# One-hots of a tile by two broadcast comparisons, pair numbers multiplied in by ScalarE, and the router's scores lowered for all tiles at once

## What was changed

In both orders, the eight `tensor_scalar` comparisons of a tile become two `tensor_tensor` comparisons over broadcast operands, without the pair's number. ScalarE multiplies the four one-hots of the tile by the pair's numbers into a third pair of buffers, `tile_number`, and TensorE reads that. ScalarE runs this for order 0 ahead of its lifts, and for order 1 between them. Both orders now share the same one-hot buffers. In the router, ScalarE copies the four scores and the negated largest one from `top8`, per tile; VectorE's per-tile subtraction becomes one over all tiles behind the loop. ScalarE's exponentials now also wait for `mark`.

```diff
@@ -1076,6 +1076,11 @@
 
                 def tile(g, b):
                     t = 2 * g + b
+                    act.wait_ge(top, t + 1)
+                    act.activation(one(shift[:, tiles(t), :]), top8[:, b, :, 0], ACT.Copy, scale=-1.0).then_inc(shifted, 1)
+                    act.activation(m.w4[:, tiles(t), :, :].rearrange("q a r k -> q (a r) k"), top8[:, b, :, 0:4], ACT.Copy)\
+                        .then_inc(less, 1)
+                    act.wait_ge(mark, t + 1)
                     for r in range(2):
                         act.wait_ge(shifted, t + 1)
                         act.wait_ge(exp_done, 4 * g)
...
 
                 over_tiles(act, tile)
 
-                act.wait_ge(less, TILES)
+                act.wait_ge(lowered, 1)
                 act.activation(m.w4[:, :, :, :], m.w4[:, :, :, :], ACT.Exp).then_inc(e4, 1)
...
@@ -1109,15 +1114,12 @@
                     ins.then_inc(index, 1)
                     dve.tensor_copy(four[:, b, :, 0:4], top8[:, b, :, 0:4]).then_inc(four_set, 1)
 
-                    dve.tensor_tensor(m.w4[:, tiles(t), :, :].rearrange("q a r k -> q (a r) k"), top8[:, b, :, 0:4],
-                                      top8[:, b, :, 0:1].broadcast_to([P, 2, 4]), ALU.subtract).then_inc(less, 1)
                     dve.wait_ge(four_set, t + 2).then_inc(passed, 1)
 
                     for r in range(2):
                         ins = dve.match_replace(marked[:, r, :], four[:, b, r, :], m.bank[2 * b + r][:, 0:P], HIGHEST)
                     ins.then_inc(mark, 1)
 
-                    dve.tensor_scalar(one(shift[:, tiles(t), :]), top8[:, b, :, 0], -1.0, None, ALU.mult).then_inc(shifted, 1)
                     dve.wait_ge(index, t + 1)
                     dve.tensor_copy(m.index4[:, tiles(t), :, :].rearrange("q a r k -> q (a r) k"),
                                     index8[:, b, :, 0:4])
...
                 over_tiles(dve, tile)
 
-
+                dve.wait_ge(less, TILES)
+                dve.wait_ge(shifted, TILES)
+                dve.tensor_tensor(m.w4[:, :, :, :], m.w4[:, :, :, :], shift[:, :, :].unsqueeze(3).broadcast_to([P, TILES, 2, 4]),
+                                  ALU.add).then_inc(lowered, 1)
                 dve.wait_ge(e4, 1)
                 dve.reduce_sum(sum4[:, :, :], m.w4[:, :, :, :], AX.X).then_inc(dsum, 1)
                 dve.wait_ge(dsum, 1)
...
@@ -1198,8 +1203,7 @@
         self.lo = sb(f"lo{r}", [P, GROUP, 4])
         self.begun = area(2 * STEPS).rearrange("q (a n) -> q a n", a=2)
         self.rule = area(STEPS)
-        self.row_hot = area(2 * 4 * P).rearrange("q (b k n) -> q b k n", b=2, k=4)
-        self.tile_hot = area(2 * 4 * SLOT_TILES).rearrange("q (b k n) -> q b k n", b=2, k=4)
+        self.row_hot, self.tile_hot, self.tile_number = hots
...
@@ -1251,11 +1255,11 @@
                 t = g * GROUP + j
                 if t >= 2:
                     dve.wait_ge(self.placed, t - 1)
-                for k in range(4):
-                    dve.tensor_scalar(self.row_hot[:, t % 2, k, :], m.iota[:, 1:P + 1], self.lo[:, j, k:k + 1], None,
-                                      ALU.is_equal)
-                    ins = dve.tensor_scalar(self.tile_hot[:, t % 2, k, :], m.iota[:, 0:SLOT_TILES],
-                                            self.hi[:, j, k:k + 1], m.pair_id[:, t, k:k + 1], ALU.is_equal, ALU.mult)
+                dve.tensor_tensor(self.row_hot[:, t % 2, :, :], m.iota[:, 1:P + 1].unsqueeze(1).broadcast_to([P, 4, P]),
+                                  self.lo[:, j, :].unsqueeze(2).broadcast_to([P, 4, P]), ALU.is_equal)
+                ins = dve.tensor_tensor(self.tile_hot[:, t % 2, :, :],
+                                        m.iota[:, 0:SLOT_TILES].unsqueeze(1).broadcast_to([P, 4, SLOT_TILES]),
+                                        self.hi[:, j, :].unsqueeze(2).broadcast_to([P, 4, SLOT_TILES]), ALU.is_equal)
                 ins.then_inc(self.hot, 1)
...
@@ -1288,11 +1292,22 @@
         pe.transpose(m.bank[self.BANKS[t % GROUP]][:, 0:P], m.cum[self.r][:, t * P:(t + 1) * P], m.ident[:, :])\
             .then_inc(self.turned, 1)
 
+    def number(self, act, t):
+
+        m = self.m
+        act.wait_ge(self.hot, t + 1)
+        if t >= 2:
+            act.wait_ge(self.placed, t - 1)
+        for k in range(4):
+            ins = act.activation(self.tile_number[:, t % 2, k, :], self.tile_hot[:, t % 2, k, :], ACT.Copy,
+                                 scale=m.pair_id[:, t, k:k + 1])
+        ins.then_inc(self.numbered, 1)
+
     def place(self, pe, t):
         m = self.m
-        pe.wait_ge(self.hot, t + 1)
+        pe.wait_ge(self.numbered, t + 1)
         for k in range(4):
-            mm = pe.matmul(m.bank[7][:, P:P + SLOT_TILES], self.row_hot[:, t % 2, k, :], self.tile_hot[:, t % 2, k, :],
+            mm = pe.matmul(m.bank[7][:, P:P + SLOT_TILES], self.row_hot[:, t % 2, k, :], self.tile_number[:, t % 2, k, :],
                            start=(t == 0 and k == 0), stop=(t == TILES - 1 and k == 3))
         mm.then_inc(self.placed, 1)
...
     cleared, reordered = p.sem("feat_cleared"), p.sem("feat_reordered")
     with ExitStack() as mem:
         sb = lambda n, shape, dt=F32: mem.enter_context(nc.sbuf_tensor("order_" + n, shape, dt))
-        order = [SlotOrder(p, m, r, area, sb) for r in range(2)]
+        hots = [area(2 * 4 * n).rearrange("q (b k n) -> q b k n", b=2, k=4) for n in (P, SLOT_TILES, SLOT_TILES)]
+        order = [SlotOrder(p, m, r, area, sb, hots) for r in range(2)]
         windows = Windows(nc, p, m, 0, "feat", m.xn_rows, a["L0_ffn_f_know"], m.fk_parts, 2, DH, 1, NEURONS,
                           m.wide, m.tail[:, :].rearrange("q (o n) -> q o n", o=1), order[0].stepped)
...
@@ -1572,8 +1588,12 @@
 
             @block.scalar
             def _(act):
+                for t in range(TILES):
+                    order[0].number(act, t)
                 for t in range(SLOT_TILES):
                     windows.lift(act, t)
+                    if t % 2 == 0 and 0 <= t // 2 - GROUP < TILES:
+                        order[1].number(act, t // 2 - GROUP)
                 for t in range(SLOT_TILES):
                     windows.lift_back(act, t)
                 sums.load(act, range(1, TURNS, 2))
```

More of the change, by code:

```diff
@@ L1010, in route @@
 def route(nc, p, m):
-    (z_ready, z_out, logits_ready, top, index, shifted, exp_done, mark, four_set, hot, hot_turned, hot_out, less, e4, dsum,
+    (z_ready, z_out, logits_ready, top, index, shifted, exp_done, mark, four_set, hot, hot_turned, hot_out, less, lowered, e4, dsum,
      denom, inverse, passed) = [p.sem("route_" + n) for n in (
          "z_ready", "z_out", "logits_ready", "top", "index", "shifted", "exp_done", "mark", "four_set", "hot",
-         "hot_turned", "hot_out", "less", "e4", "dsum", "denom", "inverse", "passed")]
+         "hot_turned", "hot_out", "less", "lowered", "e4", "dsum", "denom", "inverse", "passed")]
     N = PADDED // 8
@@ L1178, with __init__ @@
     BANKS = (2, 3, 4, 5, 6)
-    def __init__(self, p, m, r, area, sb):
+    def __init__(self, p, m, r, area, sb, hots):
         self.m, self.r = m, r
         (self.cleared, self.counted, self.step, self.incl_ready, self.masked, self.turned, self.zmax, self.split,
-         self.hot, self.placed, self.table_read, self.begun_ready, self.steps_ready, self.stepped, self.listed, self.spread, self.before_ready,
+         self.hot, self.numbered, self.placed, self.table_read, self.begun_ready, self.steps_ready, self.stepped, self.listed, self.spread, self.before_ready,
          self.found) = [
             p.sem(f"order{r}_" + n) for n in (
-                "cleared", "counted", "step", "incl_ready", "masked", "turned", "zmax", "split", "hot", "placed",
+                "cleared", "counted", "step", "incl_ready", "masked", "turned", "zmax", "split", "hot", "numbered", "placed",
                 "table_read", "begun_ready", "steps_ready", "stepped", "listed", "spread", "before_ready", "found")]
```

## The program it belongs to

```python
logits_fk = jnp.einsum('bsd,nd->bsn', x @ W_fk + b_fk, emb_fk_n)
logits_rk = jnp.einsum('bsd,nd->bsn', x @ W_rk + b_rk, emb_rk_n)
w_fk, _ = topk_sparsify(jax.nn.softmax(logits_fk, axis=-1), K)   # K = 4 of 128, divided by their sum
w_rk, _ = topk_sparsify(jax.nn.softmax(logits_rk, axis=-1), K)
h   = einsum('bsnr,bsn->bsr', einsum('bsd,ndr->bsnr', x, f_know), w_fk)
out = einsum('bsnd,bsn->bsd', einsum('bsr,nrd->bsnd', h, r_know), w_rk)
```

## Baseline

| | us |
|---|---|
| median of 3 runs | 1724.48 (1719.64 to 1744.41) |
| the profiled execution | 1723.72 |
| its span in the trace | 1721.9 |
| TensorE busy | 1182.3 (69%) |
| VectorE busy | 973.5 (57%) |
| ScalarE busy | 413.5 (24%) |
| GpSimd busy | 700.8 (41%) |

### Its profile

The page is one execution under the profiler, slowest core; times in us unless marked ns, Lnnn a source line. Parts: engine busy times, 40 slices in busy tenths (PEclk is TensorE's granted clock), DMA queues, the critical chain, the costliest instruction groups (busy, mean ns, idle before and its releaser), DMA issues. The chain is left out here.

```text
span 1721.9 us, 29236 instructions
## 1 busy us (share of the span) xinstructions
PE 1182.3 (69%) x8244; PEld 913.1 (53%) x8244; DVE 973.5 (57%) x4696; ACT 413.5 (24%) x1176; POOL 700.8 (41%) x744
## 2 busy tenths in 40 slices
PE   7998976546467878607767733867787877108997
PEld 6865763335366878506667731434444466105765
DVE  5843555888685333253334429469999954722321
ACT  2343223400122222102222211424333312001121
POOL 1210040000766377617767751057777640060221
PEclk9998987566588887758888875968667666558999
DMA  9002001000224655464446636100000000052330
GB/s 279 11 1 76 2 4 54 0 1 2 77 71 118 170 169 170 134 207 131 133 136 187 184 96 200 37 1 2 2 2 2 2 1 1 0 189 84 92 103 10
DMA packets 118917, 135.16 MB, mean 78 GB/s; under 512 B 19532, under 2 KB 100094, under 8 KB 118772
## 3 DMA queue, kind: packets, MB, share of 16 engines
q1 hardware_dynamic: 95092, 91.25, 18.4%
q0 software_dynamic: 18416, 36.75, 7.1%
q10 hardware_dynamic: 5264, 5.39, 1.0%
HBM read 102.95 MB, written 31.43 MB: 78 GB/s over the span
## 5 line engine op out<-in xcount | busy, mean ns | idle before, releaser
L1391 POOL DMA_INDIRECT ring<-xn_rows,source x98 | 103.4, 1055 | 228.1 <-DVE source L1264 175.3
L1430 PE MATMUL bank<-tail,ring 128*96 x900 | 161.2, 317 | 46.8 <-issue 44.9
L1464 DVE COPY arena<-bank 96x256 f32 x225 | 94.8, 421 | 154.3 <-PE bank L1430 136.4
L1430 PE MATMUL bank<-arena,ring 96*128 x900 | 147.0, 314 | 35.6 <-issue 32.6
L1430 PEld LDWEIGHTS bank<-arena,ring 96*128 96x128 f32 x900 | 136.8, 228 | 39.3 <-issue 39.1
L1430 PEld LDWEIGHTS bank<-tail,ring 128*96 128x96 f32 x900 | 129.3, 194 | 53.3 <-issue 49.6
L1464 DVE COPY tail<-bank 128x128 f32 x225 | 65.8, 292 | 118.8 <-PE bank L1430 108.3
L1878 DVE MAX8 tail<-tail 128x8 f32<-128x49 f32 x900 | 106.7, 194 | 42.8 <-ACT tail L1940 42.8
L1411 PE MATMUL bank<-ident,ring 128*96 128x128 f32 (+1 forms) x294 | 75.0, 329 | 77.6 <-DMA ring<-hidden_rows,source 63.4
L1391 POOL DMA_INDIRECT ring<-hidden_rows,source x98 | 92.5, 944 | 70.2 <-DMA hidden_rows<-arena 40.6
L1399 POOL DMA_INDIRECT fk_parts<-ring,target x98 | 94.9, 968 | 47.0 <-ACT ring L1483 26.9
(11 more groups left out here) (287 smaller groups left out, 2556.9 us busy)
## 6 DMA issues: line engine op xcount, KB each, us to landing
ring<-L_ffn_f_know SPq DMA_DIRECT2D x225, 96.0 KB
ring<-L_ffn_r_know SPq DMA_DIRECT2D x225, 96.0 KB, 2.3
ring<-rk_parts SPq DMA_DIRECT2D x24, 384.0 KB, 3.6
arena<-L_ffn_w SPq DMA_DIRECT2D x16, 576.0 KB, 4.7
arena<-x SPq DMA_DIRECT2D x4, 1920.0 KB, 19.7
moe_in<-zeros SPq DMA_DIRECT2D x1, 3136.0 KB, 13.2
arena<-moe_in SPq DMA_DIRECT2D x8, 392.0 KB, 4.8
arena<-fk_parts SPq DMA_DIRECT2D x2, 1280.0 KB, 13.4
```

The costliest lines, as they stand in the source:

```text
L1391: pool.indirect_dma_start(out=self.x[:, t % X_RING, :], out_offset=None, in_=self.rows, in_offset=bass.IndirectOffsetOnAxis(ap=self.m.sour ...
L1430: mm = pe.matmul(m.bank[2 + s % 4][0:self.op, o * WINDOW:(o + 1) * WINDOW], self.w[:, s % W_RING, h, o * self.op:(o + 1) * self.op], self. ...
L1464: dve.tensor_copy(self.product_of[:, :, bass.ds(begins[s % LOADS], WINDOW)], m.bank[2 + s % 4][0:self.op, 0:self.oh * WINDOW].rearrange("q ...
```

## Expected

VectorE was taken to set the pace in the orders, with the loop over two buffers close to it. The sum was 1724.5 + 4 (orders) - 2.5 (router), so 1726 us, range 1712 to 1742.

## Measured

New time over old: 1.0429, so slower.

The kernel takes 1798.66 us (median of 4, 1783.69 to 1812.13) where it took 1722.06 us. The ratio is 1.0429, with an interval of 1.0353 to 1.0505: it is slower, by some 75 us, and not within 2% as forecast. Run again beside the experiments, the same kernel gave 1791.97 against 1729.66 us, ratio 1.0376 (1.0285 to 1.0467). Ratios leave out the executions that ran in a slower state, medians do not, and the profiled execution of after (1812.13 us) ran in it.

A forecast was written before the change was run, and what follows sets the result against it.

The forecast's parts named there:

- the same +2 us as order 0: Order 1: priced like order 0 at 2 us longer, both orders together at +4 us.
- The loop over two buffers in order 0: Order 0: tile t waits for placing of t-2; loop 3.3 us for two tiles, 1.67 us a tile against 1.76.
- VectorE's saving: Both orders: VectorE loses some 0.65 us of work a tile, 33 us over 50 tiles, little reaching the end.
- The router's 2.5 us: Router: two small operations leaving VectorE save 3 us over 25 tiles, less 0.5 us for the joint subtraction.
- The way to the other side: Orders: idle TensorE slows, loop takes 5 us for two tiles, +0.75 us a tile, about 1762 us; chance of slower 0.05.

## Looking back

### Why the prediction was wrong

The prediction was 1726 us and no change; the measured time is 1798.66 us. The change acts on two sorts of the pairs of token and neuron, 25 tiles each: order 0, which runs alone, and order 1, which runs beside the gathering of the sorted rows. In each, VectorE makes a tile's one-hots, ScalarE now multiplies the pairs' numbers in, and TensorE places the tile with matmuls.

**The step that failed: order 1 was given the same +2 us as order 0, from a loop over two buffers.** In order 1, ScalarE does more than multiply the numbers in: it also lifts gathered tiles, that is, it copies what TensorE has transposed out of TensorE's banks, and the change put each tile's numbers behind the lift of a gathered tile whose transposes TensorE does only after it has placed the tile before. So numbers, placing, transposes and lifts of one tile had to be done before the next tile's numbers could begin. In the trace the next one-hots lay ready at 548.37 us while ScalarE sat idle until 551.26 in front of a waiting lift. That ring turned in 4.63 us a tile, and order 1 took 130.0 us instead of 72.9. This is the main cause, and it was shown by moving the numbers past two lifts in ScalarE's queue, and nothing else: order 1 fell to 77.8 us and the kernel to 1736.39 us, 0.65% above the one before. With three buffers instead of two and the queue as it was, order 1 stayed at 130.1 us. The diff's lines on ScalarE's queue, read beside TensorE's loop over the gathered tiles, show the ring; the prediction took them as work and not as an order.

The Trainium skill, "TensorE: Matmul & The Clock Gate", section "Architectural detail: the array is 16× 32×32, not 1× 128×128", says that ScalarE's queue is strictly first in, first out. The trace agrees: ScalarE stood idle 2.76 us in front of the lifts, with the input of the numbers behind them ready.

**The loop over two buffers in order 0: right as a mechanism, mis-sized.** Since a one-hot buffer is free again only when its tile has been placed, two tiles were to take one pass through VectorE, ScalarE and TensorE, 3.3 to 3.6 us with the handovers. The three measured 1.16, 1.18 and 2.03 us, 4.5 us with the handovers, and order 0 grew by 11.4 us (9.5 to 10.5 in three other traces with the same order 0) and not by 2. Two terms were off. ScalarE's four multiplications were taken as 0.85 us, from two plain copies; with a per-partition scale one takes 363 ns, and four take 1.18 us. And the placing was taken as 1.13 to 1.4 us, while in order 0 TensorE waited 31.4 us for its one-hots instead of 26.1 and had a granted clock of 0.54 instead of 0.70; at the lower level a tile's placing took 2.03 us. With three buffers order 0 took 66.8 us, and with two buffers but the numbers multiplied in by VectorE 66.6: the cost there is that of a third engine in a loop over two buffers.

The Trainium skill, "ScalarE: Activation LUTs", section "What ACT_TABLE_LOAD costs", gives 186 ns + 0.833 ns an element for an activation, 93 ns more for each per-partition operand, and an overlap of 93 ns back to back. By that formula of the Trainium skill, an estimate for 98 elements with one such operand is 186 + 82 + 93 = 361 ns; the trace has 363.

**VectorE's saving: right, and worth little by itself.** The two comparisons took 0.69 and 0.56 us, 1.1 us from one tile's start to the next (399.78 to 400.87) as forecast, and VectorE's busy time in the orders fell by 33 us. When the numbers were multiplied in by VectorE as well, with nothing on ScalarE, each order was about 3 us shorter than before; the kernel's time, at a ratio of 1.0037 (0.9994 to 1.0079), shows no gain.

**The router's 2.5 us: not there.** The two small operations that left VectorE were priced at 0.07 us a tile each, by the distance of their starts. With the router's part of the change alone the ratio was 0.999 (0.9949 to 1.0032), and the router took 70.9 us before and after. From the copy of the four scores to the start of the search and replacement VectorE needs 0.29 us in either trace (331.78 to 332.07 before, 321.01 to 321.30 after): the subtraction that left had stood in a wait of VectorE for its own copy. From the start of the second replacement to the comparison behind it, it needs 0.41 us in either trace on every second tile (335.22 to 335.63, 324.43 to 324.84) and 0.33 against 0.31 on the others: the negation had stood in such a wait as well.

**The way to the other side** that the prediction named, a loop of 5 us for two tiles with slower matmuls and 1762 us for the kernel, came near order 0, where the loop took 4.5 us. It lacked the ring of one tile in order 1, where two tiles took 9.3 us.

How much of the 4.63 us is the lower clock was not run by itself. That the low clock came of the ring is what the runs support: with the queue reordered order 1 had 0.77, with its old comparisons 0.78. These rows of the kernel before, at the upper level, give an estimate:

```profile
481.76 1.03 PE L1295 MATMUL bank<-tail 128*128 128x98 f32 x8
...
483.15 0.65 ACT L1418 ACTIVATE arena<-bank 96x256 f32<-96x256 f32 x2 [0.76 <-PE bank L1411]
```

From the start of a tile's placing to the end of the two lifts it took 2.04 us there (481.76 to 483.80), and 3.51 us in the ring (548.56 to 552.07). By that estimate the ring at the upper level would turn in some 3.2 us, and its twenty turns inside the groups would be some 29 us shorter, of the 57 that order 1 lost.

### What to carry to other kernels

When a step is moved to another engine, write down that engine's queue and ask, for each instruction in it, what it waits for; an instruction that waits for a later stage of the same pipeline, standing ahead of the moved step, can close a ring of one tile. Here that ring took order 1 from 72.9 to 130.0 us, and a third buffer did not open it (130.1 us). A moved step also adds its length and a handover to the loop over the buffers, so two engines with two buffers become three with two, and a third buffer is worth trying: here it took order 0 from 80.5 to 66.8 us. A stretch where no engine is busy for more than 60% and two engines wait for each other may be such a ring; the timeline of one turn shows whether it is. A long wait alone does not: ScalarE waited 60.6 us for the transposes before the change as well, and it cost nothing while no other engine waited for what stood behind.

### What the runs showed of the hardware

TensorE's granted clock followed the work of the stretch and not the clock of the stretch ahead. In order 1 with the ring, where TensorE waited 53.2 of 130 us for the numbers, it was 0.50, after an order 0 at 0.54 and, with three buffers, after one at 0.69. Without the ring, where TensorE waited 26.5 of 77.8 us (queue reordered) and 22.5 of 72.5 us (old comparisons in order 1), it was 0.77 and 0.78, after an order 0 at 0.59 in both cases. At the lower level a tile's placing took 2.03 us, at the upper 1.03 to 1.13.

The start of the router lay between 272.9 and 295.0 us in the eight traces, though the code ahead of it is the same; the whole change has the two latest starts, 283.9 and 295.0 us. The later it starts, the lower the granted clock was in that code: from 129 us to the router's start it was 0.89 for the two earliest (272.9 and 273.2 us), 0.84 for a start at 279.9, 0.82 at 283.9 and 0.74 at 295.0. Why the clock fell there was not found.
